# Scores and context each split in two around a projection unit, with two buffers for the two parts of x

**Profile.** The page is one execution under the profiler, slowest core; times in us unless marked ns, Lnnn a source line. Parts: engine busy times, 40 slices in busy tenths (PEclk is TensorE's granted clock), DMA queues, the critical chain, the costliest instruction groups (busy, mean ns, idle before and its releaser), DMA issues. The chain is left out here.

```text
span 1517.5 us, 56545 instructions
## 1 busy us (share of the span) xinstructions
PE 1371.9 (90%) x25040; PEld 1283.9 (85%) x25040; DVE 897.1 (59%) x2362; ACT 546.9 (36%) x1230; POOL 353.0 (23%) x359
## 2 busy tenths in 40 slices
PE   7999999999999889999899999985889988888985
PEld 7988898988899889898889888875788888888884
DVE  4555555555445445455455545453588888888884
ACT  4222222222222222222222222221566666666661
POOL 0010100101101001010010100010356556555654
PEclk9999999999999999999999999996799999999996
DMA  4000010000000000100001000011011111111110
GB/s 140 17 20 17 17 27 17 21 17 17 22 22 20 17 17 19 25 18 19 17 19 26 17 19 16 17 35 53 21 42 49 47 48 44 48 43 49 49 38 28
DMA packets 51628, 46.04 MB, mean 30 GB/s; under 512 B 11540, under 2 KB 49848, under 8 KB 51384
## 3 DMA queue, kind: packets, MB, share of 16 engines
q1 hardware_dynamic: 51112, 41.89, 9.9%
q10 hardware_dynamic: 272, 0.52, 0.1%
HBM read 25.60 MB, written 8.39 MB: 22 GB/s over the span
## 5 line engine op out<-in xcount | busy, mean ns | idle before, releaser
L256 PE MATMUL proj_ps<-xT_hi,w_hi 128*128 128x256 f32 x1024 | 293.2, 286 | 1.5 <-DVE xT_lo L421 1.5
L256 PE MATMUL proj_ps<-xT_lo,w_hi 128*128 128x256 f32 x1024 | 290.1, 283 | 0.0
L256 PE MATMUL proj_ps<-xT_hi,w_lo 128*128 128x256 f32 x1024 | 290.1, 283 | 0.0
L504 POOL TENSOR_TENSOR prob<-prob,rowinv 128x512 f32<-128x512 f32 x64 | 67.3, 1052 | 887.2 <-DVE rowinv L458 887.2
L256 PEld LDWEIGHTS proj_ps<-xT_hi,w_hi 128*128 128x128 f32 x1024 | 196.3, 192 | 2.3 <-issue 2.1
L472 DVE TENSOR_TENSOR vecT_lo<-sv_ps,vecT_hi 128x1024 fp32r<-128x1024 f32 x64 | 78.4, 1225 | 202.1 <-ACT vecT_hi L394 202.1
L256 PEld LDWEIGHTS proj_ps<-xT_lo,w_hi 128*128 128x128 f32 x1024 | 196.4, 192 | 0.0
L256 PEld LDWEIGHTS proj_ps<-xT_hi,w_lo 128*128 128x128 f32 x1024 | 196.3, 192 | 0.0
L308 PE MATMUL oy_ps<-wo_hi,vecT_hi 128*128 128x256 f32 x512 | 157.1, 307 | 2.1 <-DVE vecT_lo L472 2.0
L308 PE MATMUL oy_ps<-wo_lo,vecT_hi 128*128 128x256 f32 x512 | 150.1, 293 | 6.5 <-issue 6.5
L308 PE MATMUL oy_ps<-wo_hi,vecT_lo 128*128 128x256 f32 x512 | 149.4, 292 | 0.6 <-issue 0.6
(11 more groups left out here) (163 smaller groups left out, 3301.6 us busy)
## 6 DMA issues: line engine op xcount, KB each, us to landing
x_nat<-in_x_dram SPq DMA_DIRECT2D x256, 32.0 KB, 1.9
x_res<-in_x_dram SPq DMA_DIRECT2D x256, 32.0 KB, 1.8
c<-yT SPq DMA_DIRECT2D x32, 256.0 KB, 2.6
out_dram<-y SPq DMA_DIRECT2D x64, 128.0 KB, 1.8
q_nat<-in_ctx_dram SPq DMA_DIRECT2D x32, 77.0 KB
yT<-in_L_attn_Wkv_dram SPq DMA_DIRECT2D x4, 512.0 KB, 6.9
yT<-in_L_attn_Wo_dram SPq DMA_DIRECT2D x2, 512.0 KB, 9.3
qT<-in_L_xattn_W_l_dram SPq DMA_DIRECT2D x1, 1024.0 KB, 5.7
```

The lines of the kernel that those rows point to most:

```text
L256: ins = pe.matmul(bank[:, h * TOK:(h + 1) * TOK], w[:, j // 4, k, c * P:(c + 1) * P], t[:, k, :], start=(m == 0), stop=(m == 5))
L504: pool.tensor_tensor(prob[:], prob[:], rowinv[:].unsqueeze(2).broadcast_to([P, NH, L]), ALU.mult).then_inc(prob_done, 1)
```

**Timings so far.**

| what | value |
|---|---|
| median time, three runs | 1521.52 us |
| time of the profiled execution / its span in the profile | 1519.25 us / 1517.5 us |
| PE busy, share of the span | 1371.9 us, 90% |
| DVE / ACT / POOL busy | 897.1 / 546.9 / 353.0 us |
| PE busy in 60 to 1000 us (attention) | 887.23 of 940 us, granted clock 0.99 |
| first L308 matmul right after scores / the ones after it | 0.39 us / 0.28 us |

**Reference program.**

```python
def _L0_attn_ref(h, Wq, Wkv, Wo):          # 16 heads of 64, D = 256, sequence of 32, 256 columns
    scale = 1.0 / np.sqrt(D_HEAD).astype(np.float32)
    q = (h @ Wq).reshape(L, B, N_HEAD, D_HEAD)
    k, v = jnp.split(h @ Wkv, 2, axis=-1)
    ...
    score = jnp.einsum('ibnd,jbnd->ijbn', q, k) * scale
    prob = jax.nn.softmax(score, axis=1)
    vec = jnp.einsum('ijbn,jbnd->ibnd', prob, v).reshape(L, B, N_HEAD * D_HEAD)
    return vec @ Wo
x = _layernorm(x + _L0_attn_ref(x, L0_attn_Wq, L0_attn_Wkv, L0_attn_Wo), axis=-1)
```

**Change tried.** The scores and the context of a group are each run in two halves of eight heads; unit 0 of a group stands between the halves of the scores, unit 3 between those of the context. The scores wait only for the first four evacuations on each of ScalarE and VectorE (q and k); the wait for all six, which covers v, moves to the context. The high and low parts of x have two buffers. The turn of x for step `s + 2` and its split move from group 1 to group 0 of step `s`. The evacuations on ScalarE and VectorE are reordered to match. The loads on the sync engine's queue are as before.

```diff
-        xT_hi = sb("xT_hi", [P, KT, TOK], F32R)
-        xT_lo = sb("xT_lo", [P, KT, TOK], F32R)
+        xT_hi = [sb(f"xT_hi{u}", [P, KT, TOK], F32R) for u in range(2)]
+        xT_lo = [sb(f"xT_lo{u}", [P, KT, TOK], F32R) for u in range(2)]
...
-                def scores(T, u, g):
-
-                    if above_zero(T):
-                        pe.wait_ge(vlo_done, T)
-                    if g == 0:
-                        pe.wait_ge(evac_act, (T // SGT + 1) * (NPROJ // 2))
-                        pe.wait_ge(evac_dve, (T // SGT + 1) * (NPROJ // 2))
-                    for n in range(NH):
+                def scores(T, u, g, half):
+                    if half == 0:
+
+                        if above_zero(T):
+                            pe.wait_ge(vlo_done, T)
+
+                        pe.wait_ge(evac_act, T // SGT * (NPROJ // 2) + 4)
+                        pe.wait_ge(evac_dve, T // SGT * (NPROJ // 2) + 4)
+                    for n in range(half * NH // 2, (half + 1) * NH // 2):
...
-                def context(T, u, g):
-
-                    pe.wait_ge(probT_done, T + 1)
-                    pe.wait_ge(sub_done, T + 1)
-                    for n in range(NH):
+                def context(T, u, g, half):
+                    if half == 0:
+                        pe.wait_ge(probT_done, T + 1)
+                        pe.wait_ge(sub_done, T + 1)
+                        pe.wait_ge(evac_act, (T // SGT + 1) * (NPROJ // 2))
+                        pe.wait_ge(evac_dve, (T // SGT + 1) * (NPROJ // 2))
+                    for n in range(half * NH // 2, (half + 1) * NH // 2):
...
                     for g in range(SGT):
                         T = s * SGT + g
-                        scores(T, u, g)
+
+                        def units(*which):
+                            if ahead:
+                                for j in which:
+                                    proj(s + 1, 6 * g + j)
+
+                        scores(T, u, g, 0)
+                        units(0)
+                        scores(T, u, g, 1)
                         if above_zero(T):
                             project_out(T - 1)
-                        if ahead:
-                            for j in range(6 * g, 6 * g + 3):
-                                proj(nxt, j)
-                        context(T, u, g)
+                        units(1, 2)
+                        context(T, u, g, 0)
+                        units(3)
+                        context(T, u, g, 1)
                         if above_zero(T):
                             ytr(T - 1)
-                        if ahead == 2 and g == SGT - 1:
+                        if ahead == 2 and g == 0:
                             xtr(u, pair + 1)
-                        if ahead:
-                            for j in range(6 * g + 3, 6 * g + 6):
-                                proj(nxt, j)
+                        units(4, 5)
...
-                    if ahead == 2:
-                        xhi(s + 2)
+                        if ahead == 2 and g == 0:
+                            xhi(s + 2)
...
-                    if ahead == 2:
-                        xlo(s + 2)
+                        if ahead == 2 and g == 0:
+                            xlo(s + 2)
```

More of the change, by code:

```diff
@@ L249, in proj @@
                     bank = proj_ps[j % 2]
+                    hi, lo = xT_hi[s % 2], xT_lo[s % 2]
                     if j < 8:
@@ L254, in proj @@
                             for k in range(KT):
-                                for w, t in ((w_hi, xT_hi), (w_hi, xT_lo), (w_lo, xT_hi)):
+                                for w, t in ((w_hi, hi), (w_hi, lo), (w_lo, hi)):
                                     ins = pe.matmul(bank[:, h * TOK:(h + 1) * TOK], w[:, j // 4, k, c * P:(c + 1) * P],
@@ L262, in proj @@
                         for k in range(KT):
-                            for t, w in ((xT_hi, w_hi), (xT_hi, w_lo), (xT_lo, w_hi)):
+                            for t, w in ((hi, w_hi), (hi, w_lo), (lo, w_hi)):
                                 ins = pe.matmul(bank[:], t[:, k, g * P:(g + 1) * P], w[:, 2, k, h * 512:(h + 1) * 512],
@@ L281, in scores @@
                                             kT[u][r:r + DH, n // 2, t0:t0 + L], start=True, stop=True)
-                    ins.then_inc(score_done, 1)
-                def context(T, u, g):
-                    pe.wait_ge(probT_done, T + 1)
-                    pe.wait_ge(sub_done, T + 1)
-                    for n in range(NH):
+                    if half:
+                        ins.then_inc(score_done, 1)
+                def context(T, u, g, half):
[5 more added lines that the diff above has]
+                    for n in range(half * NH // 2, (half + 1) * NH // 2):
                         r = (n % 2) * DH
@@ L293, in context @@
                                             probT[rows, n % 2 * (NH // 2) + n // 2, :], start=True, stop=True)
-                    ins.then_inc(pv_done, 1)
+                    if half:
+                        ins.then_inc(pv_done, 1)
                 def project_out(T):
@@ L320, in step @@
                 def step(s, u, pair, ahead):
-                    nxt = s + 1
                     for g in range(SGT):
                         T = s * SGT + g
-                        scores(T, u, g)
+                        def units(*which):
[5 more added lines that the diff above has]
+                        scores(T, u, g, 1)
                         if above_zero(T):
                             project_out(T - 1)
-                        if ahead:
-                            for j in range(6 * g, 6 * g + 3):
-                                proj(nxt, j)
-                        context(T, u, g)
+                        units(1, 2)
+                        context(T, u, g, 0)
+                        units(3)
+                        context(T, u, g, 1)
                         if above_zero(T):
                             ytr(T - 1)
-                        if ahead == 2 and g == SGT - 1:
+                        if ahead == 2 and g == 0:
                             xtr(u, pair + 1)
-                        if ahead:
-                            for j in range(6 * g + 3, 6 * g + 6):
-                                proj(nxt, j)
+                        units(4, 5)
                 pe.wait_ge(s_ident, 1)
@@ L362, in xhi @@
                     act.wait_ge(xT_done, s + 1)
-                    if above_zero(s * NPROJ):
-                        act.wait_ge(proj_done, s * NPROJ)
-                    act.activation(xT_hi[:], xT_ps[:], ACT.Copy).then_inc(xhi_done, 1)
+                    if above_zero((s - 1) * NPROJ):
+                        act.wait_ge(proj_done, (s - 1) * NPROJ)
+                    act.activation(xT_hi[s % 2][:], xT_ps[:], ACT.Copy).then_inc(xhi_done, 1)
                 def evac(s, u, j):
@@ L384, in step @@
                         T = s * SGT + g
+                        if ahead:
+                            evac(s + 1, 1 - u, 6 * g)
                         act.wait_ge(sub_done, T + 1)
@@ L387, in step @@
                         if ahead:
-                            evac(s + 1, 1 - u, 6 * g)
                             evac(s + 1, 1 - u, 6 * g + 2)
@@ L420, in xlo @@
                     dve.wait_ge(xhi_done, s + 1)
-                    dve.tensor_tensor(xT_lo[:], xT_ps[:], f(xT_hi[:]), ALU.subtract).then_inc(xlo_done, 1)
+                    dve.tensor_tensor(xT_lo[s % 2][:], xT_ps[:], f(xT_hi[s % 2][:]), ALU.subtract).then_inc(xlo_done, 1)
                 def evac(s, u, j):
@@ L466, in step @@
                             .then_inc(probT_done, 1)
+                        if ahead:
+                            evac(s + 1, 1 - u, 6 * g + 1)
                         if above_zero(T):
@@ L469, in step @@
                         if ahead:
-                            evac(s + 1, 1 - u, 6 * g + 1)
+                            evac(s + 1, 1 - u, 6 * g + 3)
                         dve.wait_ge(vhi_done, T + 1)
@@ L473, in step @@
                         if ahead:
-                            evac(s + 1, 1 - u, 6 * g + 3)
                             evac(s + 1, 1 - u, 6 * g + 5)
-                    if ahead == 2:
-                        xlo(s + 2)
+                        if ahead == 2 and g == 0:
+                            xlo(s + 2)
                 def weights_lo(n):
```

**Predicted.** The prediction took TensorE to bound the attention, busy for 887 of 940 us; 1521.5 - 25 (wait for v) + 72 (wait for x) + 13 (splits) - 6 (issue waits) gave about 1575 us, range 1545 to 1612 us.

**Effect.** New time over old: 1.0559, so slower.

The changed kernel took 1606.09 us (median of 4 runs, 1598.09 to 1614.32) against 1521.37 us before: the ratio is 1.0559, with a 95% interval of 1.0499 to 1.0619. It is slower by 85 us. The time lies inside the predicted range and 31 us above the predicted point.

A forecast was written before the change was run, and what follows sets the result against it.

The forecast's parts named there:

- The wait for x: TensorE at the turn of x in group 0: waits some 2.5 us for the load in 29 steps, +72 us.
- The prediction's rival: Load of x: lands before its turn after all, about 1503 us; faster by over 0.2% was given 0.10.
- The clock: TensorE's granted clock: if the new waits also lower it, the time goes towards 1615 us; not in the sum.
- The price of the splits: Scores and context on TensorE: two extra splits of each group cost some 0.1 us each, about +13 us.
- The waits named issue: TensorE's waits named issue, 19.2 us: may shrink with shorter runs of small matmuls, -6 us.
- The wait for v: Scores on TensorE: their wait for the last evacuation of v, 25.4 us in 29 waits, is removed.

**Why the prediction was right, and which term was short.**

The prediction named the new wait and forecast a slower kernel; the time came out 31 us above its point.

**The main cause.** The change asks for the turn of x earlier, but leaves its load on the sync engine's queue behind the residual columns, which wait for a residual sum of the same step. With only the order of these loads changed, so that x was there in time, and TensorE's program left as it was, the kernel took 1494.7 us instead of 1606.1. The profiles of the two account for the difference: spans of 1612.5 and 1492.3 us, 120.2 us apart, made, within 1 us, of 67.7 us in which TensorE waited for x and 53.4 us in which it was busy longer with the same matmuls at a lower granted clock (0.94 against 1.00 from 60 to 1000 us).

**The wait for x: right.** The prediction took 2.5 us in each of 29 steps, 72 us, from the time of the residual sum, the twelve loads issued behind it, and the distance from the scores to the new place of the turn. Measured: 2.33 us in 29 steps. In one step of the changed kernel the turn was reached 9.5 us after the scores and x was there after 12.2 us, where the prediction had 9.0 and 11.4 us: each a little late, and the difference held. The prediction's rival, that x lands in time after all, had a price of 1503 us; with the order of the loads changed, so that it did, the kernel took 1494.7 us.

**The clock: the term that was mis-sized.** The prediction put it at nothing in its sum and named it only as what could take the time some 40 us higher, just past the top of its range of 1612 us ("if the new waits also lower the granted clock, it goes towards 1615 us"). The clock fell behind 26 of the 29 waits, and TensorE was busy 53.4 us longer. With the early turn alone, in the kernel before, the clock fell to 0.94 as well, so that the halves are not its cause; that kernel took 1632.4 us. With the load of x moved up by two places on the queue the waits were 1.28 us on average, only 5 of 26 were followed by such a stretch, and the added busy time was 17.3 us. The trace of before held a sign of it: all eight of its waits named issue of 2.23 us and more were followed by matmuls at half pace. The Trainium skill says on the page "TensorE: Matmul & The Clock Gate", in the section "HAM oscillation — how this bites in real kernels", that a wait for a DMA that recurs with each tile can lower the clock again in every tile; the trace agrees, with matmuls 0.22 instead of 0.12 us apart behind such a wait.

**The price of the splits: a third of what it was.** The prediction took 0.1 us for each extra split, 13 us in all, from the longer duration of one matmul. With the halves alone a step without waits named issue kept TensorE busy for 30.94 instead of 29.54 us at full clock: 0.35 us for each split, some 43 us in all. The Trainium skill's page "TensorEngine Tiling (Array Packing)" states under "Key Properties" that a change of the tiling mode drains TensorE; the trace fits, as the first full matmul after the scores takes 0.39 us and its neighbours 0.28 us.

**The waits named issue: more was won.** The prediction took 6 us of the 19.2 us before the scores. With the output projection's they were 26.3 us; with the halves alone they fell to 7.1 us, and in the change whole they are gone. The stretches at the lower clock behind the longer of them went too, worth some 16 us by estimate (the 43 us of the splits less the 27.5 us by which TensorE was busy longer with the halves alone). So the halves alone cost only 9 us, 1530.5 beside 1521.6 us. What these waits are the profile doesn't say.

**The wait for v: right, but a part came back elsewhere.** It went, 25.4 us from 60 to 1000 us as forecast. With the halves, the relaxed wait of the scores and the turn of x put back into group 1, though, unit 0 waited 0.74 us in each of 29 steps for the split of x, 21.5 us, and the kernel took 1518.0 us; with the halves alone, the wait for v kept, it was 1530.5 us. So the relaxed wait by itself was worth 12.5 us, and 23 us more came with the early turn of x once x was there (1494.7 us). The prediction gave the early turn no worth of its own.

The sum with the sizes measured: 1519 (the profiled execution before) - 25 (v) - 26 (issue) + 26 (busier with x in time, 1397.5 - 1371.9: the splits less the old stretches at the lower clock) + 68 (x) + 53 (clock) = 1615 us, beside 1614.3 us of the profiled execution. The predicted 1575 us owed a part of its nearness to luck: the splits were some 30 us too cheap, and the waits named issue with their clock some 36 us too small a gain. These two misses nearly cancel, and what is left is the clock.

**What to carry to other kernels.**

When a use is moved earlier in a software pipeline, follow its whole supply backwards, the order of the issuing queue included: a load behind another load's wait is as late as that wait, and its slack shows in the profile as the distance from its landing to the old use. A wait that recurs on TensorE in each step is to be priced with its echo, the stretch at the lower clock behind it: look in the trace of before for matmuls at half pace behind idle stretches of like length (here 0.21 instead of 0.12 us apart, behind eight waits of 2.23 to 2.82 us), and add that to the wait. A split is priced by the length of a whole step at full clock, not by the duration of one matmul. And a removed wait is won in full only if the next thing in program order isn't waiting for the same late engine.

**What the runs showed that was not expected.**

The clock gave the wait for x an echo of four fifths of its size: 53.4 us beside 67.7 us. It was not in proportion: waits of 2.33 us on average were followed by a stretch at half pace in 26 of 29 steps, waits of 1.28 us on average in 5 of 26, with 17.3 us of added busy time. Breaking a run of 128 small matmuls in two cost 0.35 us for each split, some 43 us, and yet the net loss was 9 us: most of the waits named issue went (26.3 to 7.1 us), and with them the stretches at the lower clock that had followed the longer ones.
